# Skipping the empty lanes of a gather: an out-of-range index and a bound on layer one's indirect loads

## The chip, the cores and the metric

The kernel runs on one core of a Trainium2 chip. The metric is the device time of one execution in microseconds (us); for the kernel before, three runs gave a median of 1216.3 us (1215.48 to 1218.1). The engines are TensorE (PE in the profile, PEld for its weight loads), VectorE (DVE), ScalarE (ACT), GpSimd (POOL) and SyncE (SP, which here only issues transfers).

## The reference

Two graph layers over 8192 nodes with 128 features. The adjacency matrix is int32, 8192 x 8192 (268 MB), and each entry is 1 with probability 0.000488, which makes about 4 edges in a row and 512 in a tile of 128 rows.

```python
h = jnp.maximum(_layernorm(x, axis=-1), 0.0)
x = x + _L0_gnn_ref(h, adj, L0_gnn_W, L0_gnn_a)   # masked softmax attention over neighbours, elu
h = jnp.maximum(_layernorm(x, axis=-1), 0.0)
x = x + _L1_gnn_ref(h, adj, L1_gnn_Wq, L1_gnn_Wk) # cosine attention, 0.5 * prop + 0.5 * features
# layer one:  e = leaky_relu(h@W@a_src [i] + h@W@a_dst [j]);  softmax over j with adj > 0;  att @ (h@W)
# layer two:  softmax over j of cos(Kn[i], Qn[j]);  att @ features;  a row without an edge keeps its features
```

A row without any edge gets in layer one the mean over all nodes.

## The kernel before

A first stage (to about 60 us) normalises x, projects it by W, and writes a table `rows0` to DRAM: one row of 132 floats (528 bytes) for each node, behind a spare row 0 that holds the mean. The main loop then goes over 64 tiles of 128 rows, one tile a step, as a software pipeline in which each engine's step `s` works on several tiles at once (`s - 1` to `s - 8`, "lag" in the code):

- SP loads the tile's adjacency rows, 2 halves of 2 MB (L713), into a buffer of two tiles; a half is loaded again when PE and ACT have read the half of two tiles before. Behind the two loads it stores one finished tile of layer two's table `rows1` (L732, 66 KB).
- ACT sums the adjacency (L927, two instructions of 4096 columns a tile) to count the entries. At the head of its step it writes `row_out` (L948), and for that it first waits until the store of two steps before has landed.
- PE packs 16 columns into one word (L1043), and DVE finds the set bits and from them each edge's node.
- The edges of a tile are spread over 640 lanes, 5 chunks of 128 partitions. The lanes form two sides of 320: side 0 takes columns 0 to 4095 and has chunks 0 and 1 and partitions 0 to 63 of chunk 2; side 1 has the rest. The edges (some 256 a side) fill a side's lanes from its first; the lanes behind them have no edge. For these `node_1` is 0, so that they gather the spare row 0. A row with no edge at all takes one lane of its own with node 0.
- DVE (lag 3) writes `gather_at` (L1411); POOL (lag 4) issues 5 indirect loads, one for each chunk, that fetch 128 rows each from `rows0` into `G` (L809, called from L833, L839 and L842). Between the second and the third of them POOL computes `rs` (L836), which waits for DVE's `ve` (L1316); behind the fifth comes `invs` (L848). POOL runs in program order.
- DVE (lag 5) waits for the gathered rows at `z` (L1292). DVE, ACT and DVE turn them to weights, PE sums the rows by weight (L1098, `collected`). POOL's gathers wait for `collected` of two tiles before, since `G` has two buffers.

From step 42 on POOL also issues the first of layer two's gathers (`gather_left`, 60 of them before step 64), from `rows1` by `edge_node`, which this change leaves as it is. After the main loop and its drain (to about 880 us) layer two goes over the tiles again, and its gathers are paced by POOL.

All DMAs share 16 DMA engines. In the profile q1 are the transfers that SP issues and q0 are POOL's indirect ones.

Of the kernel before, what the change touches and what calls it, by code (L numbers as in the profile page):

```python
# [7 lines left out]
N = 8192  # L8
D = 128
P = 128  # L10
# [14 lines left out]
CHUNKS = 5  # L25
# [11 lines left out]
LANE = SLOTS + 4  # L37
# [5 lines left out]
SLOPE = 0.01  # L43
MASKED0 = 1e12
MASKED1 = 9e15

F32 = mybir.dt.float32
I32 = mybir.dt.int32
# [49 lines left out]
def build(nc, x, adj, w0, a0, wq, wk, out):  # L98
    ctx = ExitStack()
    with ctx:  # L100
# [85 lines left out]
        pick = sb("pick", [P, CHUNKS, SLOTS])  # L186
        picked = sb("picked", [P, CHUNKS, SLOTS])
        node_1 = sb("node_1", [P, CHUNKS])
        gather_at = sb("gather_at", [P, 2, CHUNKS], U32)
        edge_src = sb("edge_src", [P, 2, CHUNKS, 2])  # L190
        G = sb("G", [P, 2, CHUNKS, ROW])
# [89 lines left out]
        spread_ready = sem("spread_ready")  # L281
        spread_out = sem("spread_out")
        listed = sem("listed")
        gathered = [sem(f"gathered{p}") for p in range(2)]
        logit_ready = sem("logit_ready")
        weight_ready = sem("weight_ready")
# [472 lines left out]
        @block.gpsimd  # L759
        def _(pool):  # L760
            nc.gpsimd.memset(ident[:], 0.0).then_inc(consts, 1)
            nc.gpsimd.memset(ones[:], 1.0).then_inc(consts, 1)
            nc.gpsimd.memset(minus_half[:], -0.5).then_inc(consts, 1)
            nc.gpsimd.memset(stage[:], 1.0).then_inc(consts, 1)
            nc.gpsimd.memset(row_out[:], 1.0).then_inc(consts, 1)
            pool.wait_ge(consts, 5)
            nc.gpsimd.affine_select(out=ident[:], in_=ident[:], compare_op=ALU.not_equal, fill=1.0,
                                    base=0, pattern=[[-1, P]], channel_multiplier=1).then_inc(consts, 1)
            nc.gpsimd.memset(h0_sum[:], 0.0).then_inc(h0_added, 1)

            def rsqrt_var(g, par):
                after(pool, var_ready, g + 1)
                after(pool, h0_ready, g - 1)
                nc.gpsimd.tensor_tensor(rstd[:, par], ve[:, par], minus_half[:], ALU.pow) \
                    .then_inc(rstd_ready, 1)

            def add_h0(g, par):
                after(pool, h0_ready, g + 1)
                after(pool, h0_added, g + 1)
                nc.gpsimd.tensor_tensor(h0_sum[:], h0_sum[:], h0[:, par].rearrange("p k d -> p (k d)"),  # L780
                                        ALU.add).then_inc(h0_added, 1)

            def both(g, par):
                rsqrt_var(g, par)
                add_h0(g - 2, par)
            rsqrt_var(0, 0)
            rsqrt_var(1, 1)
            pairs(pool, 2, GROUPS, both)
            add_h0(GROUPS - 2, 0)
            add_h0(GROUPS - 1, 1)  # L790


            nc.gpsimd.affine_select(out=tri[:], in_=ones[:], compare_op=ALU.is_gt, fill=0.0,
                                    base=0, pattern=[[1, P]], channel_multiplier=-1).then_inc(sp_const, 1)

            def iota(tile, pattern, base, multiplier):
                nc.gpsimd.iota(tile, pattern, base=base, channel_multiplier=multiplier,
                               allow_small_or_imprecise_dtypes=True).then_inc(sp_const, 1)
            iota(lane[:], [[1, P]], 0, 0)
            iota(edge_mid[:], [[1, SIDE]], 0, 0)  # L800
            iota(slot_lane[:], [[-P, CHUNKS], [1, SLOTS]], 0, -1)
            iota(word_column[:], [[SEG, SEGS], [0, HITS]], 1 - LOWEST * WORDS, 0)
            for par in range(2):
                iota(row_info[:, par, LANE:LANE + 1], [[0, 1]], 1, 1)
            nc.gpsimd.memset(spare1[:, 0:D + 1], 0.0)
            nc.gpsimd.memset(spare1[:, D + 1:ROW], 1.0).then_inc(spare_ready, 1)

            def gather(rows, table, nodes, landed):
                nc.gpsimd.indirect_dma_start(  # L809
                    out=rows, out_offset=None, in_=table,  # L810
                    in_offset=bass.IndirectOffsetOnAxis(ap=nodes, axis=0)).then_inc(landed, 16)

            def gather_left(first, last):

                for k in range(first, last):
                    t, c, ph = k // LEFT, k % LEFT, k // LEFT % 4
                    if c == 0:
                        after(pool, l_gathered[ph], (t - ph) * (16 * LEFT // 4))
                    gather(GL[:, t, c], rows1[0:N // SIDES + 1, :], edge_node[:, t, c:c + 1], l_gathered[ph])

            first = 42

            def step(s, par):
                odd = 1 - par
                if isinstance(s, int) and s == 4:
                    pool.wait_ge(spare_stored, 32)
                    for p in range(2):
                        pool.wait_ge(stored0[p], 16 * GROUPS // 2)
                if due(s, 4):
                    after(pool, listed, s - 4 + 1)  # L830
                    after(pool, collected, s - 6 + 1)
                    for c in range(2):
                        gather(G[:, par, c], rows0, gather_at[:, par, c:c + 1], gathered[par])  # L833
                if due(s, 7):
                    after(pool, v_ready, s - 7 + 1)
                    nc.gpsimd.tensor_tensor(rs1[:, odd:odd + 1], ve1[:], minus_half[:, 0:1], ALU.pow) \  # L836
                        .then_inc(r_ready, 1)
                if due(s, 4):
                    gather(G[:, par, 2], rows0, gather_at[:, par, 2:3], gathered[par])  # L839
                if due(s, 4):  # L840
                    for c in range(3, CHUNKS):
                        gather(G[:, par, c], rows0, gather_at[:, par, c:c + 1], gathered[par])  # L842
                if isinstance(s, int) and first <= s < T:
                    done = LEFT * EARLY * (s - first) // (T - first)
                    gather_left(done, LEFT * EARLY * (s - first + 1) // (T - first))
                if due(s, 8):
                    after(pool, norms_kept, s - 8 + 1)
                    nc.gpsimd.tensor_tensor(invs[:, par], n2s[:, par], minus_half[:, 0:2],  # L848
                                            ALU.pow).then_inc(inv_ready, 1)
            for s in range(10):  # L850
                step(s, s % 2)
            pairs(pool, 10, first, step)
            for par in range(2):
                pool.wait_ge(stored1[par], 16 * T // 4)

            for s in range(first, T):
                step(s, s % 2)
            done = LEFT * EARLY

            pool.wait_ge(bits_ready, 2 * T)  # L860
            pool.wait_ge(halves_added, 2 * T)
            for s in range(T, T + LAGS):
                step(s, s % 2)
                gather_left(done, done + IN_DRAIN[s - T])
                done = done + IN_DRAIN[s - T]
            gather_left(done, LEFT * (EARLY + AHEAD))
            for par in range(2):
                pool.wait_ge(stored1[par], 16 * T // 2)
            pool.wait_ge(flag_ready, 1)
            with pool.If(pool.value_load(flag[0:1, 0:1]) != 0):  # L870
                general_gpsimd(pool)
            with pool.Else():
                def step_b(s, ph):
                    if due(s, 0):
                        after(pool, b_sum, s - 4 + 1)
                        for c in range(LEFT, CHUNKS):
                            gather(GR[:, ph, c - LEFT], rows1, edge_node[:, s, c:c + 1], b_gathered[ph])

                for s in range(T):
                    step_b(s, s % 4)  # L880
                    if s + EARLY + AHEAD < T:
                        gather_left(LEFT * (s + EARLY + AHEAD), LEFT * (s + EARLY + AHEAD + 1))
# [259 lines left out]
        def _(dve):  # L1142
# [125 lines left out]
            def step(s, par):  # L1268
# [61 lines left out]
                if lag(3):  # L1330
                    after(dve, spread_out, s - 3 + 1)
                    by_at = mark(nc.vector.tensor_tensor(first_by[:], by_edge[odd][:, :, FIRST:FIRST + SIDES],
                                                         side[:], ALU.mult))
                if lag(2):
                    chain.need(used_at)
                    count_at = mark(nc.vector.tensor_reduce(count[:, s - 2, 1:4:2], used[:], AX.X, ALU.add))
# [67 lines left out]
                if lag(3):  # L1404
# [3 lines left out]
                    nc.vector.tensor_scalar(edge_row[:, t, :], by_edge[odd][:, :, LANE], -1.0, None, ALU.add)  # L1408
                    chain.need(node_at)
                    nc.vector.tensor_scalar(edge_node[:, t, :], node_1[:], 0.0, float(N), ALU.max, ALU.min)  # L1410
                    nc.vector.tensor_scalar(gather_at[:, odd], node_1[:], 0.0, float(N), ALU.max, ALU.min) \  # L1411
                        .then_inc(listed, 1)
                if lag(1):
                    chain.need(rest_at)
                    power_at = mark(highest(2, rest[:, 1]))
# [119 lines left out]
```

## Time and profile before

| | |
|---|---|
| median of three runs | 1216.3 us |
| the profiled execution | 1216.73 us |
| its span | 1215.0 us |
| first stage | 0 to about 60 us |
| main loop (layer one, and the table of layer two) | about 60 to 880 us |
| layer two | about 880 to 1215 us |
| busy | PE 70%, DVE 69%, ACT 70%, POOL 62% |
| POOL's indirect DMAs | 640, half of them layer one's; 43.29 MB |

The span is the time from the first to the last instruction of the profiled execution; the execution's own time is 1.7 us more. A busy share over the whole span is an average over three stages with different limits, so the rows below are taken by stage. Inside the main loop a step repeats, and what one costs can be read from a few of them: where an engine sat idle, and what ended that.

### The profile page before, as it was taken

To read this page: it belongs to the slowest core of one execution; us is meant where nothing else is said; L and a number is where in the kernel's file an instruction comes from. 1 tells how busy PE (TensorE), PEld (TensorE's weight loads), DVE (VectorE), ACT (ScalarE), POOL (GpSimd) and SP (SyncE) were. 2 spreads that over 40 slices of the span, in tenths; PEclk is the share of its full clock that TensorE was granted. 3 is DMA by queue.
4 is the path that set the end of the run, shared out by engine and by line. 5 is a ranking of instruction groups with operands and counts; after the bars stand their busy time and mean duration, and the time that the engine had idled before them with its cause. 6 is when DMAs were issued, how large, how long until landed. Compare 5 with 4: busy or idle time off the path is not lost.

```text
span 1215.0 us, 19987 instructions
## 1 busy us (share of the span) xinstructions
PE 849.8 (70%) x4120; PEld 572.1 (47%) x4120; DVE 834.1 (69%) x5581; ACT 847.6 (70%) x1569; POOL 753.9 (62%) x820
## 2 busy tenths in 40 slices
PE   4657767768777776777777687777525676676675
PEld 3533434444444444444444344445315565566665
DVE  6866667877777776877676677777514444777776
ACT  4778878878888887888787787875214344676665
POOL 4533445555555555556677766777777777777774
PEclk9787878887787878787787778776556667899998
DMA  7988999999999999999999999992222233333332
GB/s 227 327 288 329 416 414 373 399 376 397 406 384 387 386 393 390 374 384 385 363 395 378 385 370 384 387 361 45 49 55 61 64 66 62 69 71 71 67 66 58
DMA packets 68718, 329.92 MB, mean 272 GB/s; under 512 B 14995, under 2 KB 39957, under 8 KB 52245
## 3 DMA queue, kind: packets, MB, share of 16 engines
q1 hardware_dynamic: 48148, 285.69, 59.6%
q0 software_dynamic: 20480, 43.29, 15.8%
q8 instruction: 25, 0.41, 0.1%
q14 instruction: 65, 0.52, 0.1%
HBM read 316.08 MB, written 12.85 MB: 271 GB/s over the span
## 4 chain that ended last, share of the span: by engine, by line
DMA 38%; POOL 22%; PE 12%; issue 11%; ACT 10%; DVE 5%; SPq 1%; POOLq 0%; ACTq 0%; DVEq 0%
DMA rows<-row_out 25%; POOL room L809 17%; ACT summed_half L927 8%; DMA G<-rows,gather_at 6%; PE bank L1043 5%; DMA room<-in_adj 3%; POOL G L809 3%; DMA rows<-room 2%; PE bank L1090 2%; DMA room<-rows,edge_node 2%; PE bank L1098 1%; PE bank L1135 1%; POOL rs L836 1%; SPq L713 1%; PE bank L1127 1%
## 5 line engine op out<-in xcount | busy, mean ns | idle before, releaser
L927 ACT ACTIVATE summed_half<-room 128x4096 uint8<-128x4096 int32 x128 | 461.7, 3607 | 8.5 <-DMA room<-in_adj 4.4
L809 POOL DMA_INDIRECT G<-rows,gather_at x320 | 311.1, 972 | 173.8 <-issue 84.3
L809 POOL DMA_INDIRECT room<-rows,edge_node x320 | 312.2, 976 | 96.4 <-issue 93.9
L1043 PE MATMUL bank<-room,planes 128*128 128x512 fp8e5 x1024 | 328.3, 475 | 0.0
L1043 PEld LDWEIGHTS bank<-room,planes 128*128 128x128 fp8e5 x1024 | 118.9, 117 | 187.4 <-issue 124.9
L1127 PE MATMUL bank<-H,away 128*128 (+1 forms) x640 | 105.0, 321 | 103.2 <-DVE away L1257 103.2
L1498 DVE CUSTOM_DVE_ANT_0 room<-bank,room 128x128 f32<-128x128 f32 x320 | 73.0, 287 | 115.5 <-DMA room<-rows,edge_node 106.8
L1127 PEld LDWEIGHTS bank<-H,away 128*128 128x128 f32 x640 | 91.5, 224 | 116.3 <-issue 89.2
L909 ACT ACTIVATE away<-edge_mid,neg_mid 128x320 f32<-128x320 f32 x256 | 127.9, 547 | 15.2 <-DVE neg_mid L1370 9.6
L948 ACT ACTIVATE row_out<-X,nm,rs 128x128 f32<-128x128 f32 x64 | 31.4, 491 | 126.0 <-DMA rows<-row_out 126.0
L1098 PEld LDWEIGHTS bank<-G,collect 128*128 128x128 f32 x640 | 96.7, 225 | 47.4 <-DVE collect L1264 37.1
L1098 PE MATMUL bank<-G,collect 128*128 128x130 f32 x640 | 98.3, 308 | 19.7 <-DVE collect L1264 19.6
L996 ACT ACTIVATE room<-room,weight 128x130 f32<-128x130 f32 (+1 forms) x320 | 101.0, 391 | 14.1 <-ACT weight L992 13.6
L1135 PE MATMUL bank<-room,collect 128*128 128x130 f32 x640 | 105.1, 322 | 7.5 <-ACT room L996 4.3
L848 POOL TENSOR_TENSOR invs<-n2s,minus_half 128x2 f32<-128x2 f32 x64 | 54.2, 846 | 83.6 <-DVE n2s L1419 82.5
L1264 DVE TENSOR_SCALAR collect<-lane,edge_row,weight 128x128 f32<-128x128 f32 x320 | 93.6, 355 | 14.0 <-ACT weight L959 11.7
L1135 PEld LDWEIGHTS bank<-room,collect 128*128 128x128 f32 x640 | 95.9, 232 | 15.0 <-issue 14.3
L992 ACT ACTIVATE weight<-logit 128x5 f32<-128x5 f32 x64 | 13.3, 208 | 124.6 <-DVE logit L1511 124.6
L1082 PE MATMUL bank<-ident,row_out 128*128 128x128 f32 x64 | 24.2, 379 | 107.8 <-ACT row_out L948 107.6
L1090 PE MATMUL bank<-wqk,h2T 128*128 128x384 f32 x128 | 91.9, 815 | 4.1 <-DVE h2T L1329 4.1
L1257 DVE TENSOR_SCALAR away<-away,reach 128x320 f32<-128x320 f32 x256 | 88.3, 385 | 3.6 <-ACT away L909 3.5
L1106 PEld LDWEIGHTS bank<-row_info,away 128*128 128x128 f32 x640 | 83.0, 196 | 10.9 <-DVE away L1257 0.9
(157 smaller groups left out, 1445.2 us busy)
## 6 DMA issues: line engine op xcount, KB each, us to landing
room<-in_adj SPq DMA_DIRECT2D x128, 2048.0 KB, 10.0
G<-rows,gather_at POOLq DMA_INDIRECT x320
room<-rows,edge_node POOLq DMA_INDIRECT x320, 2.7
rows<-room SPq DMA_DIRECT2D x16, 264.0 KB, 4.2
rows<-row_out SPq DMA_DIRECT2D x64, 66.0 KB, 13.3
out_rows<-hp SPq DMA_DIRECT2D x64, 64.0 KB
w0x<-in_w SPq DMA_DIRECT2D x1, 64.0 KB, 1.9
room<-in_wq SPq DMA_DIRECT2D x1, 64.0 KB, 1.8
```

What stands on the lines that cost most here:

```text
L809: nc.gpsimd.indirect_dma_start(out=rows, out_offset=None, in_=table, in_offset=bass.IndirectOffsetOnAxis(ap=nodes, axis=0)).then_inc(lande ...
L909: last = nc.scalar.activation(away[:, par, h * SIDE:(h + 1) * SIDE], edge_mid[:], ACT.Abs, bias=neg_mid[:, t, h:h + 1])
L927: nc.scalar.activation(summed_half[:], wide[:, par, h * HALF:(h + 1) * HALF], ACT.Copy, accum_out=entries[:, t, h:h + 1]).then_inc(halves_ ...
L996: last = nc.scalar.activation(GW[:, par, c, 0:D + 2], edges_of(s - 2, (ph - 2) % DEEP, c)[:, 0:D + 2], ACT.Copy, scale=weight[:, par, c:c ...
L1043: last = nc.tensor.matmul(words[par], planes[:, k], low_byte[:, par, k * WORDS:(k + 1) * WORDS], start=(k == 0), stop=(k == BITS - 1))
L1090: nc.tensor.matmul(qku[par], h2T[:], wqk[:].rearrange("p a d -> p (a d)"), start=True, stop=True).then_inc(q_ready, 1)
L1098: last = nc.tensor.matmul(agg[odd], collect[:, odd, c], G[:, odd, c, 0:D + 2], start=(c == 0), stop=(c == CHUNKS - 1))
L1106: last = nc.tensor.matmul(by_edge[par][:, c], spread[:, par, c * P:(c + 1) * P], row_info[:, par], start=True, stop=True)
L1127: last = nc.tensor.matmul(u_edge[odd][c], spread[:, odd, c * P:(c + 1) * P], H[:, s - 1, :], start=True, stop=True)
L1135: last = nc.tensor.matmul(agg[odd], collect[:, odd, c], GW[:, odd, c, 0:D + 2], start=(c == 0), stop=(c == CHUNKS - 1))
L1257: last = nc.vector.tensor_scalar(spread[:, par, h * SIDE:(h + 1) * SIDE], away[:, par, h * SIDE:(h + 1) * SIDE], reach[:, t, h:h + 1], Non ...
L1264: last = nc.vector.tensor_scalar(collect[:, par, c], lane[:], edge_row[:, t, c:c + 1], weight[:, par, c:c + 1], ALU.is_equal, ALU.mult)
```

## The change

The lanes without an edge are told apart by the column LANE of `by_edge`, which is the row number plus one, and 0 where no row owns the lane. For those `gather_at` becomes 16384 (plus node_1, which is 0 there), beyond the table's 8193 rows. Layer one's 320 gathers get a bound of N = 8192 and the mode in which an index beyond it is no error: the lane isn't fetched and keeps what it had. So that it holds finite numbers, `G` is cleared once at the start. The lane's weight in `collect` is zero either way. A row without an edge still fetches row 0. `edge_node`, and with it layer two's gathers, stay.

```diff
+            nc.gpsimd.memset(G[:], 0.0).then_inc(lanes_cleared, 1)
...
+            def gather_edges(par, c):
+
+                nc.gpsimd.indirect_dma_start(
+                    out=G[:, par, c], out_offset=None, in_=rows0,
+                    in_offset=bass.IndirectOffsetOnAxis(ap=gather_at[:, par, c:c + 1], axis=0),
+                    bounds_check=N, oob_is_err=False).then_inc(gathered[par], 16)
...
+                    pool.wait_ge(lanes_cleared, 1)
...
                     for c in range(2):
-                        gather(G[:, par, c], rows0, gather_at[:, par, c:c + 1], gathered[par])
+                        gather_edges(par, c)
...
+                    nc.vector.tensor_scalar(no_edge[:], by_edge[odd][:, :, LANE], 0.0, SKIPPED, ALU.is_equal,
+                                            ALU.mult)
...
-                    nc.vector.tensor_scalar(gather_at[:, odd], node_1[:], 0.0, float(N), ALU.max, ALU.min) \
-                        .then_inc(listed, 1)
+                    nc.vector.scalar_tensor_tensor(gather_at[:, odd], node_1[:], 0.0, no_edge[:], ALU.max,
+                                                   ALU.add).then_inc(listed, 1)
```

On DVE the order of a step in the middle of the loop, at the new instruction, is this before:

```order
L1325 TENSOR_SCALAR logit<-lg 128x5
L1329 COPY h2T<-bank 128x128
L1332 TENSOR_TENSOR first_by<-bank,side 128x10
L1336 TENSOR_REDUCE count<-used 128x2
L1208 MAX top<-bank 128x8 x2
```

And this now:

```order
L1337 TENSOR_SCALAR logit<-lg 128x5
L1341 COPY h2T<-bank 128x128
L1344 TENSOR_TENSOR first_by<-bank,side 128x10
L1346 TENSOR_SCALAR no_edge<-bank 128x5
L1350 TENSOR_REDUCE count<-used 128x2
L1220 MAX top<-bank 128x8 x2
```

One instruction of 5 columns came in behind `first_by`; all else keeps its place. POOL has one memset more at its start, PE, ACT and SP have the same rows as before.

## Rows read from the trace of the kernel before

**Rows 1.** Busy time by stretch: length; PE, PEld, DVE, ACT, POOL; clock; DMA share; GB/s

```profile
100.00:150.00 50.00, 36.18 (x166) 20.75 (x164) 34.05 (x249) 41.40 (x40) 22.57 (x25) 0.76 1.01 406
...
600.00:700.00 100.00, 74.62 (x328) 44.08 (x327) 71.61 (x518) 78.83 (x121) 71.71 (x78) 0.79 1.00 382
...
870.00:1000.00 130.00, 71.14 (x317) 62.04 (x318) 53.78 (x304) 46.67 (x144) 97.56 (x105) 0.62 0.27 59
```

**Rows 2.** DMA queues from 200 to 500 us: packets, MB, share of 16 engines

```profile
q1 hardware_dynamic: 10913, 108.17, 88.3%
q0 software_dynamic: 4040, 8.56, 11.6%
```

**Rows 3.** DMA queues from 500 to 800 us

```profile
q1 hardware_dynamic: 10377, 102.44, 84.9%
q0 software_dynamic: 5479, 11.58, 15.0%
```

**Rows 4.** DMA queues, one tile's five gathers, 388.5 to 398.6 us

```profile
q1 hardware_dynamic: 392, 3.88, 93.7%
q0 software_dynamic: 160, 0.34, 8.9%
```

**Rows 5.** DMA queues, next tile, gathers one and two, 402.2 to 405.05 us

```profile
q0 software_dynamic: 62, 0.14, 13.3%
```

**Rows 6.** DMA queues, same tile, gathers three to five, 405.05 to 411.1 us

```profile
q0 software_dynamic: 98, 0.20, 25.2%
```

**Rows 7.** Line L948 on ACT, from 140 to 554 us, then 554 to 820 us

```profile
L948 ACT ACTIVATE row_out<-X,nm,rs x34: 480/493/493, 146.6 to 544.0; 128x128 f32<-128x128 f32 x34
  DMA rows<-row_out: 66.5, 32
...
L948 ACT ACTIVATE row_out<-X,nm,rs x21: 492/492/493, 557.1 to 808.6; 128x128 f32<-128x128 f32 x21
  DMA rows<-row_out: 56.7, 21
```

**Rows 8.** Timeline of DVE, start, length, then what ended its idle time

```profile
399.16 0.17 DVE L1292 TENSOR_TENSOR z<-edge_src,G 128x5 f32<-128x5 f32 x1
...
401.05 0.16 DVE L1332 TENSOR_TENSOR first_by<-bank,side 128x10 f32<-128x10 f32 x1
401.12 0.18 DVE L1336 TENSOR_REDUCE count<-used 128x2 f32<-128x32 f32 x1
...
411.36 0.17 DVE L1292 TENSOR_TENSOR z<-edge_src,G 128x5 f32<-128x5 f32 x1 [1.24 <-DMA G<-rows,gather_at]
...
423.05 0.16 DVE L1292 TENSOR_TENSOR z<-edge_src,G 128x5 f32<-128x5 f32 x1
```

**Rows 9.** Timeline of POOL, the same steps

```profile
400.39 0.56 POOL L836 TENSOR_TENSOR rs<-ve,minus_half 128x1 f32<-128x1 f32 x1
401.14 1.00 POOL L809 DMA_INDIRECT G<-rows,gather_at  x1 [0.18 <-issue]
...
403.69 0.95 POOL L809 DMA_INDIRECT G<-rows,gather_at  x1 [0.31 <-issue]
...
415.90 0.95 POOL L809 DMA_INDIRECT G<-rows,gather_at  x1 [0.30 <-issue]
```

**Rows 10.** POOL's groups from 560 to 820 us: busy, mean ns, idle before

```profile
L809 POOL DMA_INDIRECT G<-rows,gather_at x103 | 100.3, 974 | 43.4 <-issue 24.5 <-PE bank L1098 18.9
...
L848 POOL TENSOR_TENSOR invs<-n2s,minus_half 128x2 f32<-128x2 f32 x21 | 17.4, 828 | 5.8 <-DVE n2s L1419 5.0
L836 POOL TENSOR_TENSOR rs<-ve,minus_half 128x1 f32<-128x1 f32 x20 | 11.4, 570 | 9.1 <-DVE ve L1316 8.9
```

**Rows 11.** Timeline of POOL at the start of the program

```profile
1.14 0.98 POOL L764 MEMSET room<- 128x1056 f32 x1
...
11.52 1.04 POOL L774 TENSOR_TENSOR rstd<-ve,minus_half 128x4 f32<-128x4 f32 x1 [8.15 <-DVE ve L1194]
```

More of the change, by code:

```diff
@@ L45 @@
 MASKED1 = 9e15
+SKIPPED = 16384.0
 F32 = mybir.dt.float32
@@ L188, in build @@
         node_1 = sb("node_1", [P, CHUNKS])
+        no_edge = sb("no_edge", [P, CHUNKS])
         gather_at = sb("gather_at", [P, 2, CHUNKS], U32)
@@ L283, in build @@
         listed = sem("listed")
+        lanes_cleared = sem("lanes_cleared")
         gathered = [sem(f"gathered{p}") for p in range(2)]
@@ L838, in step @@
                 if due(s, 4):
-                    gather(G[:, par, 2], rows0, gather_at[:, par, 2:3], gathered[par])
+                    gather_edges(par, 2)
                 if due(s, 4):
                     for c in range(3, CHUNKS):
-                        gather(G[:, par, c], rows0, gather_at[:, par, c:c + 1], gathered[par])
+                        gather_edges(par, c)
                 if isinstance(s, int) and first <= s < T:
```

## The prediction

> **What bounds the kernel now.** I read the busy times by stretch first. In the main loop the DMA engines are busy all the time, share 1.01 at 406 GB/s near 100 us and 1.00 at 382 GB/s near 650 us, while DVE, ACT, PE and POOL lie between 45% and 83% [rows 1]. After 870 us DMA falls to 0.27, and POOL is at 98 us of 130. So layer one's gathers compete for a full resource, and layer two's stage is POOL's own and isn't touched. The line of ACT that waits for a store says the same: before 34 steps ACT sat 66.5 us idle at L948, before 21 later ones 56.7 us, always for the store that SP queues behind the tile's two loads [rows 7]. The same rows give the step's length: (544.0 - 146.6) / 33 = 12.04 us in the first part, (808.6 - 557.1) / 20 = 12.58 us in the second, where POOL also gathers for layer two.
>
> Next, what the gathers take of the DMA engines. From 200 to 500 us q0 holds 11.6% of 300 us, 34.8 us, in 300 / 12.04 = 24.9 steps: 1.40 us of every engine per step [rows 2]. From 500 to 800 us it is 15.0%, 45 us in 23.9 steps: 1.88 us for 5 gathers and 2.7 of layer two's [rows 3].
>
> Last, two neighbouring tiles. One tile's five gathers (160 packets, 0.34 MB) took 8.9% of 10.1 us, 0.90 us of every engine or 0.18 us a gather, and the SP queue next to them 93.7% [rows 4]. The next tile's first two took 13.3% of 2.85 us, 0.38 us, the same 0.19 us each [rows 5]. Its last three took 25.2% of 6.05 us, 1.52 us, or 0.51 us each [rows 6]. The bytes are the same. What differs between the two halves of this tile is where the empty lanes are: chunks 0 and 1 have none, while half of chunk 2 and half of chunk 4 are empty (side 0's 64 last lanes, side 1's 64 last lanes), and these 128 descriptors all read the same 528 bytes of DRAM. My reading is that reads of one row get in each other's way, and sometimes (rows 4 show a tile without it) not. That is an inference: the trace has no address.
>
> **The change part by part.**
>
> *Rows not fetched.* 640 lanes less 512 edges is 128, 20% of layer one's descriptors. At the undisturbed price, 0.90 us a tile [rows 4], that is 0.18 us of every DMA engine per step. Both halves of the engines get the same share if an engine serves fixed partitions, as one half of each of two chunks goes.
>
> *The stalls on the shared row.* If they go with the empty lanes, a tile's gathers cost 0.8 x 0.90 = 0.72 us instead of 1.40, which is 0.68 us a step (the 0.18 included). In the second part the 2.7 gathers of layer two cost 0.49 at the same price, so 1.88 becomes 0.72 + 0.49 = 1.21, 0.67 us less. SP's own packets suffer too: 102.44 MB in 84.9% of 300 us is 402 GB/s of its busy time from 500 to 800 us, 408 in the part before, 410 beside the undisturbed tile [rows 2 to 4]. A step's 4.26 MB takes 10.39 us at 410, 10.44 at 408 and 10.60 at 402; that is 0.05 and 0.21 us more to gain. The bounds of this term: 0 below if an empty lane costs what it did; above 1.0 us a step, which is what the disturbed tile pays over the undisturbed one (0.38 + 1.52 - 0.90).
>
> *Is it on the path?* The DMA is saturated, so work taken from it is time, up to the next limit. One is the loop of gather and `rs`: z at 399.16, `rs` at 400.39, third gather issued at 401.14, fifth ended at 404.64, and the next z at 411.36 after 1.24 us of idling for that gather [rows 8, 9]. That is 5.5 us of POOL and DVE and 6.7 us of landing, 12.2 us. In the step behind it the fifth gather ended at 416.85 and z stood at 423.05 without idling, 6.2 us at most, so the loop was 11.7 us. It gives way as landings get shorter, and without the stalls I take 11.2 to 11.7. The other is POOL in the second part: of 260 us it waited for other engines only 18.9 + 5.0 + 8.9 = 32.8 us [rows 10], so it needs 227 us for 20.7 steps, 11.0 us each. ACT needs 12.04 - 66.5 / 34 = 10.1 us. The new step is 12.04 - 0.73 = 11.3 in the first part and 12.58 - 0.88 = 11.7 in the second, above all three.
>
> *The instruction added on DVE.* Small instructions follow each other there at 0.07 us (401.05 and 401.12) and last 0.16 [rows 8]. 64 of them are 4.5 us, at most 10. They stand behind `ve`, so they aren't in the loop above; they delay `count` and with it PE's packing and the reload. The full DMA queue covers that. If the cover went, 4.5 us would be lost. The changed form of `gather_at` costs nothing: the same 5 columns, one instruction for one.
>
> *The memset of G.* 1320 columns at the 0.98 us of 1056 is 1.2 us, in the 8.15 us in which POOL idles before 11.52 us [rows 11]. Nothing.
>
> *POOL's price of a bounded gather.* The trace shows none. An unbounded one is 0.97 us [rows 10]. Below: as a fifth fewer descriptors could be written, 0.1 us cheaper. Above: a whole further pass over 128 partitions, for which `rs` with its 0.57 us is the nearest row. I take no change, by the row of the same instruction; the upper end is a rival.
>
> **Sum.** Steps with gathers up to step 41: 38 x 0.73 = 28 us. Steps 42 to 63: 22 x 0.88 = 19 us. Drain and layer two: 0. Together 47 us; I take 1 off for the DVE instructions where the queue doesn't cover them. 1216.7 - 46 = 1171 us against the profiled execution, whose time stands 0.4 us above the median.
>
> **The rivals.**
>
> *A: the stalls stay.* The row is then not their cause (the tile of rows 4 read it as often and had none), but the load on DRAM of the moment, and only the bytes go: 60 x 0.18 = 11 us, 1206 us. Against it: the two gathers of the same tile without empty lanes ran undisturbed [rows 5].
>
> *B: the landing doesn't shrink.* The loop then holds the step, and DMA gets gaps instead. For it: z idled 1.24 us for a gather whose tile was disturbed, and the loop and the DMA are nearly equally long. Against it: 11.7 us in the step behind. It gives 12.04 and 12.58 as now, 1216 us. The same time comes out if a lane beyond the bound is only moved to another fixed address and still read. The Trainium skill (DMA: Bandwidth & Descriptors, Anatomy of one DMA) gives a DMA from GpSimd as about 2.0 us fixed plus its bytes at 436 GB/s; by it a fifth less of 67.6 KB shortens a landing by an estimated 0.03 us, which is this rival. The trace doesn't agree with it on the size of a landing, 6.2 to 6.7 us [rows 8, 9], so most of it is queueing, which can shrink.
>
> *C: slower, by POOL.* Suppose that the bound costs POOL 0.4 us a gather (under the 0.57 above). The loop holds three gathers: with an undisturbed 11.3 it becomes 12.5, 0.5 above now, 38 x 0.5 = 19 us. In the second part five of them bring POOL's 11.0 to 13.0, 0.4 above now, 22 x 0.4 = 9 us. In the drain, where POOL is the bound, some 20 gathers cost 8 us. 1217 + 36 = 1253 us; at 0.57 it would be near 1295. It decides from about 0.25 us in the first part ((12.04 - 11.3) / 3) and 0.32 in the second ((12.58 - 11.0) / 5). For it: POOL would have to look at each index, and what it does for a skipped one isn't known. The Trainium skill (DMA: Bandwidth & Descriptors, SWDGE vs HWDGE vs iDMA) says that software on GpSimd computes each descriptor of such a DMA, which is why a test for each row could show at all; no row here shows one. Against it: 0.97 us for 128 descriptors leaves 8 ns a descriptor, and one comparison is small beside that.
>
> **How the numbers follow.** The forecast 0.56, with its own range 1152 to 1192 (1.0 us a step is 60 us; 0.4 us is 24). A 0.16, B 0.14, C 0.13, and 0.01 for anything else. Of this kernel a run can tell about 0.2%, 2.4 us. Faster: forecast and A, 0.73. Same: B with the rest, 0.14. Slower: C, 0.13. The range has to take in B, or more than 0.2 would be left out: 1154 to 1218 us. It leaves out C and a little of the forecast's lower end.
>
> **What the changed profile would show.** q0's share from 200 to 500 us at some 6.5% instead of 11.6, and its bytes down by a fifth. If the share falls by a fifth only, A is right. L948's distance 11.3 and 11.7 us with less idling before it, and the DMA share still near 1.00; a share of 0.93 with steps of 12 us would be B. The bounded gather's mean on POOL at 0.97 us; at 1.2 or more it is C. Layer two's stretch should be as long as before, some 335 us. The prediction is wrong if the skipped lanes' packets stay in the queue's count and time, or if the steps don't shorten with them.

## The result: 1185.4 us, faster, by two thirds of what was forecast

The changed kernel takes 1185.43 us in the median (1184.89 to 1189.06, four runs) beside 1217.2 us before: ratio 0.9738, 95% interval [0.9708, 0.9768], or some 32 us. The forecast was 1171 us in a range of 1154 to 1218, so sign and range held; 46 us were forecast and 32 came. The profiled execution has a span of 1184.2 us, 30.8 us less than before.

The busy times by stretch of the changed kernel (length; PE, PEld, DVE, ACT, POOL; clock; DMA share; GB/s), to be held against [rows 1]:

```profile
100.00:150.00 50.00, 37.80 (x173) 21.42 (x172) 36.52 (x271) 43.22 (x40) 24.76 (x26) 0.77 1.01 415
200.00:500.00 300.00, 237.06 (x1078) 139.92 (x1078) 237.14 (x1737) 260.27 (x394) 172.70 (x185) 0.83 0.99 397
600.00:700.00 100.00, 78.33 (x334) 45.24 (x335) 76.70 (x556) 82.53 (x123) 76.16 (x82) 0.78 1.00 391
```

The main loop is still full of DMA (0.99 to 1.01), at 391 instead of 382 GB/s near 650 us. Its queues from 200 to 500 us, then from 500 to 800 us (packets, MB, share of 16 engines), to be held against [rows 2, 3]:

```profile
q1 hardware_dynamic: 11291, 111.52, 91.9%
q0 software_dynamic: 4201, 7.21, 6.7%
...
q1 hardware_dynamic: 10779, 104.18, 86.0%
q0 software_dynamic: 5960, 10.91, 10.9%
```

The number of q0's packets hasn't fallen (4201 against 4040, in a stretch that holds one tile more), but the bytes and above all the time have: 11.6% of the engines became 6.7%. Of the prediction's sign of being wrong, that the skipped lanes' packets stay in the queue's count and time, the count came true and the time didn't. Line z of DVE gives the step (the times are the first and last start), and the line of the store wait answers [rows 7]:

```profile
L1304 DVE TENSOR_TENSOR z<-edge_src,G x39: 154/169/171, 146.6 to 586.9; 128x5 f32<-128x5 f32 x39
L1304 DVE TENSOR_TENSOR z<-edge_src,G x17: 152/169/170, 599.7 to 791.5; 128x5 f32<-128x5 f32 x17
L1304 DVE TENSOR_TENSOR z<-edge_src,G x64: 152/169/171, 115.3 to 840.4; 128x5 f32<-128x5 f32 x64
L960 ACT ACTIVATE row_out<-X,nm,rs 128x128 f32<-128x128 f32 x64 | 31.4, 491 | 96.4 <-DMA rows<-row_out 96.4
```

The same line of the kernel before:

```profile
L1292 DVE TENSOR_TENSOR z<-edge_src,G x39: 152/169/203, 147.7 to 606.0; 128x5 f32<-128x5 f32 x39
L1292 DVE TENSOR_TENSOR z<-edge_src,G x17: 150/168/220, 619.5 to 818.7; 128x5 f32<-128x5 f32 x17
L1292 DVE TENSOR_TENSOR z<-edge_src,G x64: 150/168/220, 115.6 to 868.7; 128x5 f32<-128x5 f32 x64
```

From the fourth tile's z to the 42nd's it took 458.3 us and takes 440.3: 18.0 us, 0.47 a step (12.06 to 11.59). The step from the 42nd z to the 59th went from (818.7 - 606.0) / 17 = 12.51 us to (791.5 - 586.9) / 17 = 12.04. From the 42nd to the last z it took 262.7 and takes 253.5: 9.2 us. After the last z, 346.3 became 343.8 us, and 1.1 us came ahead of the fourth. That adds up to the 30.8 us.

### The profile page after: what moved, and what is told of

Read it like the earlier page. It is cut to its first block, busy times and chain, and to the rows that moved or that the text cites. A ratio compares the mean times of both kernels' runs of the same rounds, so it can differ in the third digit from the quotient of the medians.

```text
span 1184.2 us, 20372 instructions
## 1 busy us (share of the span) xinstructions
PE 842.2 (71%) x4120; PEld 567.9 (48%) x4120; DVE 840.0 (71%) x5645; ACT 848.5 (72%) x1569; POOL 770.1 (65%) x821
## 4 chain that ended last, share of the span: by engine, by line
DMA 32%; PE 21%; POOL 20%; issue 12%; DVE 7%; ACT 6%; SPq 1%; POOLq 0%; DVEq 0%; ACTq 0%
DMA rows<-row_out 26%; POOL room L813 17%; PE bank L1055 10%; ACT summed_half L939 3%; PE bank L1110 3%; PE bank L1102 2%; DMA room<-rows,edge_node 2%; POOL G L819 2%; DMA G<-rows,gather_at 2%; DMA room<-in_adj 1%; PE bank L1147 1%; DMA rows<-room 1%; PE bank L1139 1%; DVE top L1220 1%; PE bank L1098 1%
## 5 line engine op out<-in xcount | busy, mean ns | idle before, releaser
L819 POOL DMA_INDIRECT G<-rows,gather_at x320 | 329.3, 1029 | 167.0 <-issue 112.6
L1139 PEld LDWEIGHTS bank<-H,away 128*128 128x128 f32 x640 | 91.5, 223 | 115.8 <-issue 88.4
L921 ACT ACTIVATE away<-edge_mid,neg_mid 128x320 f32<-128x320 f32 x256 | 127.9, 547 | 17.2 <-DVE neg_mid L1384 9.2
L1110 PE MATMUL bank<-G,collect 128*128 128x130 f32 x640 | 100.9, 313 | 23.9 <-DVE collect L1276 23.8
L1147 PEld LDWEIGHTS bank<-room,collect 128*128 128x128 f32 x640 | 95.5, 231 | 13.4 <-issue 11.2
L1102 PE MATMUL bank<-wqk,h2T 128*128 128x384 f32 x128 | 85.8, 765 | 2.9 <-DVE h2T L1341 2.9
L1098 PE MATMUL bank<-count,tri 128*128 128x2 f32 x128 | 31.0, 312 | 79.5 <-DVE count L1358 79.5
```

What stands on the lines that cost most here:

```text
L819: nc.gpsimd.indirect_dma_start(out=G[:, par, c], out_offset=None, in_=rows0, in_offset=bass.IndirectOffsetOnAxis(ap=gather_at[:, par, c:c ...
L921: last = nc.scalar.activation(away[:, par, h * SIDE:(h + 1) * SIDE], edge_mid[:], ACT.Abs, bias=neg_mid[:, t, h:h + 1])
L1102: nc.tensor.matmul(qku[par], h2T[:], wqk[:].rearrange("p a d -> p (a d)"), start=True, stop=True).then_inc(q_ready, 1)
L1110: last = nc.tensor.matmul(agg[odd], collect[:, odd, c], G[:, odd, c, 0:D + 2], start=(c == 0), stop=(c == CHUNKS - 1))
L1139: last = nc.tensor.matmul(u_edge[odd][c], spread[:, odd, c * P:(c + 1) * P], H[:, s - 1, :], start=True, stop=True)
L1147: last = nc.tensor.matmul(agg[odd], collect[:, odd, c], GW[:, odd, c, 0:D + 2], start=(c == 0), stop=(c == CHUNKS - 1))
```

## The experiments

Each ratio is to the kernel before on the same chip.

**1. The bound without a skipped lane.** `-SKIPPED = 16384.0`, `+SKIPPED = 0.0`.

> The changed kernel with SKIPPED = 0: the bound on layer one's gathers, the memset and DVE's added instruction stay, but an empty lane gets index 0 again and is fetched. Theory (the gain is the shared row's stalls plus the bytes, the bound itself costs POOL 0.06 us a gather): no gain left, 1217 to 1223 us; q0 from 200 to 500 us at 11 to 12%, the bounded gather's mean at 1.03 us. Rival 1 (POOL's price is for skipped rows, not for the bound): the mean goes back to 0.97 us. Rival 2 (DVE's instruction or the changed timing gives part of the gain): 1205 us or less.

1221.4 us, ratio 1.0026 [0.9991, 1.0061]: nothing of the gain is left. POOL's group in the kernel before and in this one (busy us, mean ns):

```profile
L809 POOL DMA_INDIRECT G<-rows,gather_at x320 | 311.1, 972 | 173.8 <-issue 84.3
...
L819 POOL DMA_INDIRECT G<-rows,gather_at x320 | 328.5, 1027 | 171.4 <-issue 112.4
```

1027 ns against the 972 of the unbounded form (974 in [rows 10]), and 1029 in the changed kernel: the bound itself costs POOL 0.055 us, whether a lane is skipped or not. In layer one this hides. Rivals 1 and 2 fall.

**2. Different rows for the empty lanes, no bound.**

```diff
-                    nc.vector.tensor_scalar(no_edge[:], by_edge[odd][:, :, LANE], 0.0, SKIPPED, ALU.is_equal,
-                                            ALU.mult)
+            iota(other_row[:], [[17, CHUNKS]], 1, 61)
...
+                    nc.vector.scalar_tensor_tensor(no_edge[:], by_edge[odd][:, :, LANE], 0.0, other_row[:],
+                                                   ALU.is_equal, ALU.mult)
```

> No bound, all 128 lanes of a chunk are fetched, but an empty lane's index is 1 + 61 x partition + 17 x chunk instead of 0, so that the empty lanes read different rows. Theory (reads of one shared row stall each other): the stalls go and the bytes stay; q0 from 200 to 500 us at about 8% (0.18 us a gather, 0.9 us a step), and of the 32 us gained some two thirds, 1192 to 1200 us. Rival A (the stalls come from the load on DRAM, and the gain from the bytes): 1215 to 1220 us with q0 at 11 to 12%.

1195.45 us, ratio 0.9846 [0.9807, 0.9886]. Its queues from 200 to 500 us:

```profile
q1 hardware_dynamic: 11162, 109.67, 90.8%
q0 software_dynamic: 4136, 8.73, 7.9%
```

The bytes are those of before (8.73 MB, in a few per cent more tiles), and q0's time is down from 11.6 to 7.9%. That is 0.93 us a step (7.9% of 300 us in 25.5 steps) where it was 1.40. Of the gain of 32 us, some 20 come from this alone. What is gone is the stalls, and all that changed is which rows the empty lanes read.

**3. One other shared row, no bound.** `SKIPPED = 4097.0`, the gathers unbounded.

> No bound, an empty lane reads row 4097, one and the same for all but another than row 0. Theory (sharing is what hurts, whichever the row): as before, 1215 to 1220 us, q0 at 11 to 12%. Rival (row 0's own place in DRAM, next to nothing else's, is slow): as with distinct rows, 1192 to 1200 us. DVE's added instruction is in this kernel too, so against the kernel before it bounds that one's price.

1217.5 us, ratio 1.0032 [1.0, 1.0063], and q0 from 200 to 500 us:

```profile
q0 software_dynamic: 4002, 8.46, 10.9%
```

So it isn't row 0's place; sharing is enough. Rival A of the prediction has no account of experiment 2.

**4. No row at all.** `is_equal` becomes `is_ge`, and G is cleared to 1.0.

> Every lane's index is beyond the bound (is_ge for is_equal), G is set to 1.0 once: no row of layer one is fetched, and layer one's sums are left out that way. Theory (the SP queue's own packets keep a pace of about 404 GB/s whatever the gathers do, 10.4 us a step, and DMA is the bound): steps of 10.8 to 11.0 us, another 0.6 to 0.75 us off each of 60, 1140 to 1150 us. Rival 1 (the loop of landing, z, ve and rs is the bound in the changed kernel): the landings hardly get shorter without bytes, steps stay at 11.4, 1175 us or more, with the DMA share at 0.95 or less. Rival 2 (the gathers' stalls were what slowed SP's packets): SP's queue at 410 GB/s or more, 1130 to 1140 us.

1153.8 us, ratio 0.9501 [0.9454, 0.9548], between the ranges of the theory and of rival 1, nearer the theory's. Its queues from 200 to 500 us, and z:

```profile
q1 hardware_dynamic: 11951, 117.22, 96.7%
q0 software_dynamic: 4386, 0.08, 1.1%
...
L1304 DVE TENSOR_TENSOR z<-edge_src,G x39: 152/169/170, 144.8 to 564.7; 128x5 f32<-128x5 f32 x39
L1304 DVE TENSOR_TENSOR z<-edge_src,G x17: 155/160/170, 577.1 to 760.6; 128x5 f32<-128x5 f32 x17
```

A step is (564.7 - 144.8) / 38 = 11.05 us, where 10.8 to 11.0 was expected. Three things are in these rows. A skipped lane isn't quite nothing: 4386 packets remain, and 0.08 MB over half of them and their 8 lanes is about 4 bytes a lane (an estimate that takes the other half of the packets to carry no rows), for 1.1% of the engines or 0.12 us a step. SP's own packets run at 117.22 MB in 96.7% of 300 us, 404 GB/s, with hardly a gathered byte beside them; rival 2, and the gain in SP's pace that the prediction had counted on, fall. And DMA remains the bound: 0.66 us a step of gathering removed (0.78 less 0.12) made the step 0.54 us shorter.

**5. z behind ve.** In the changed kernel DVE's wait for the gathered rows moves down:

```diff
-                if lag(5):
-                    after(dve, gathered[odd], (s - 5 - odd) * (8 * CHUNKS) + 16 * CHUNKS)
-                    z_at = mark(nc.vector.tensor_tensor(z[:], edge_src[:, odd, :, 0], G[:, odd, :, D], ALU.add))
...
                         .then_inc(v_ready, 1)
+                if lag(5):
+                    after(dve, gathered[odd], (s - 5 - odd) * (8 * CHUNKS) + 16 * CHUNKS)
+                    z_at = mark(nc.vector.tensor_tensor(z[:], edge_src[:, odd, :, 0], G[:, odd, :, D], ALU.add))
```

> The changed kernel with DVE's wait for the gathered rows (z) moved behind ve, so that rs on POOL, and with it the third to fifth gather of the next tile, no longer wait for the landing of the fifth gather before. lz, lg and logit move with it. Theory (the DMA's gaps of about 0.1 us a step come from this loop): 0.05 to 0.15 us a step less, 1176 to 1183 us, and DMA share 1.00. Rival (DMA alone sets the step and the gaps are ends of queues): 1184 to 1187 us, no change.

1189.0 us, ratio 0.9783 [0.9743, 0.9822], no gain. Over these 39 tiles DVE now idles 4.8 us for the gathers instead of 19.5, and the step is as long ((589.3 - 146.4) / 38 = 11.66 us):

```profile
L1323 DVE TENSOR_TENSOR z<-edge_src,G x39: 153/158/215, 146.4 to 589.3; 128x5 f32<-128x5 f32 x39
  DMA G<-rows,gather_at: 4.8, 9
```

So the loop of landing, z, ve and rs doesn't hold the step. My theory of the DMA's small gaps falls.

**6. Different rows in layer two too**, unbounded, on top of the changed kernel (`edge_node` from `node_1` plus 1 + 31 x partition + 17 x chunk in the empty lanes).

> The changed kernel, and layer two's empty lanes read different rows (1 + 31 x partition + 17 x chunk) instead of row 0, without a bound. Theory (layer two is paced by POOL's 1.27 us for each gather, and its DMA share is 0.3, so stalls there are hidden): 1183 to 1187 us. Rival (the shared row lengthens layer two's landings and through them the steps): 1165 to 1178 us, with layer two's stretch shorter by 8 us or more. If layer two's gathers in the last third of layer one stall as well, up to 5 us come from there.

1205.5 us, ratio 0.9913 [0.9886, 0.9941]: 20 us slower than the changed kernel. Neither side had that. The time after the last `row_out` grew from 326.7 to 343.9 us (spans 1184.2 and 1203.3 less 857.5 and 859.4). POOL and DVE of this kernel near 1000 us:

```profile
1001.11 0.95 POOL L816 DMA_INDIRECT room<-rows,edge_node  x1 [0.30 <-issue]
1002.36 1.49 POOL L816 DMA_INDIRECT room<-rows,edge_node  x1 [0.30 <-issue]
1004.15 0.95 POOL L816 DMA_INDIRECT room<-rows,edge_node  x1 [0.30 <-issue]
...
1002.21 0.82 DVE L1502 TENSOR_TENSOR collect<-lane,edge_row 128x640 f32<-128x640 f32 x1
1006.91 0.29 DVE L1518 CUSTOM_DVE_ANT_0 room<-bank,room 128x128 f32<-128x128 f32 x1 [3.81 <-DMA room<-rows,edge_node]
```

And of the changed kernel:

```profile
1000.49 0.95 POOL L813 DMA_INDIRECT room<-rows,edge_node  x1 [0.30 <-issue]
1001.74 0.95 POOL L813 DMA_INDIRECT room<-rows,edge_node  x1 [0.30 <-issue]
...
1000.84 0.81 DVE L1496 TENSOR_TENSOR collect<-lane,edge_row 128x640 f32<-128x640 f32 x1
1004.71 0.29 DVE L1512 CUSTOM_DVE_ANT_0 room<-bank,room 128x128 f32<-128x128 f32 x1 [2.99 <-DMA room<-rows,edge_node]
```

In the slow kernel DVE's collect, with two operands from SBUF, starts just ahead of one of POOL's gathers, and that gather takes 1.49 us. In the changed kernel collect starts when a gather is already under way, and none of these is long. From 870 us to the end, 39 of the 241 gathers take more than 1.15 us here, and 3 of 240 in the changed kernel; all of them began while collect ran. What the gathers take beyond 0.95 us each adds up to 20.4 us here and 2.8 us there, and as POOL paces layer two, that difference of 17.6 us is the 17.2 us lost.

What put the two together is the landing. A tile's third gather of its own starts at 1001.74 in the changed kernel, and DVE's first instruction on the tile's rows at 1004.71, 2.97 us later; here the two are at 1004.15 and 1006.91, 2.76 us apart. Over the tiles in which DVE waited, the medians are 3.0 to 3.05 us and 2.7 to 2.8. With different rows the rows land 0.2 to 0.3 us sooner, and DVE's step, collect with it, moves against POOL's gathers by that much. This is read from the traces; no run moved the landing alone.

**7. Layer two's chunks 2 to 4 skipped by a bound** (192 gathers), on top of the changed kernel.

> The changed kernel, and chunks 2 to 4 of layer two are gathered with the bound as well (192 gathers), their empty lanes skipped. Theory (where POOL is the bound its price per bounded gather shows in full, 0.06 us each): 192 x 0.06 = 11.5 us slower than the changed kernel, 1195 to 1198 us. Rival (fewer bytes land sooner and the steps follow the landings): 1175 to 1182 us.

1209.5 us, ratio 0.9942 [0.9915, 0.997], 24 us slower than the changed kernel where 11.5 was expected. POOL's two groups from 900 to 1150 us:

```profile
L889 POOL DMA_INDIRECT room<-rows,edge_node x149 | 162.4, 1090 | 45.4 <-issue 39.6 <-PE bank L1150 5.8
L813 POOL DMA_INDIRECT room<-rows,edge_node x34 | 32.5, 957 | 10.4 <-issue 7.3 <-PE bank L1150 3.0
```

The bound accounts for about 10 us: the 192 bounded gathers have a median of 1.00 us where the unbounded have 0.95. The rest is the collision of experiment 6 again: 41 of them take more than 1.15 us (39 began under collect, the other two under DVE's `away`), and what they all take beyond 1.00 us adds up to 15.6 us, against the 2.8 us of the changed kernel. So the theory's price holds and its sum doesn't.

**8. The changed kernel without DVE's added instruction.**

```diff
-                    nc.vector.scalar_tensor_tensor(gather_at[:, odd], node_1[:], 0.0, no_edge[:], ALU.max,
-                                                   ALU.add).then_inc(listed, 1)
+                    chain.need(row_at)
+                    nc.vector.scalar_tensor_tensor(gather_at[:, odd], edge_row[:, t, :], -SKIPPED, node_1[:],
+                                                   ALU.mult, ALU.max).then_inc(listed, 1)
```

> The changed kernel without DVE's added instruction: gather_at comes in one instruction from edge_row, which is -1 in an empty lane, as the larger of -16384 x edge_row and node_1 (with a wait for edge_row on DVE's own chain). The lanes skipped are the same. Theory (DVE's added instruction delays count and through it the reloads, and opens the DMA's gaps of 0.1 us a step, which the changed kernel and all its variants show and the kernel before doesn't): 0.06 to 0.1 us a step back, 1179 to 1183 us. Rival (the gaps have nothing to do with it): 1184 to 1187 us.

1186.8 us, ratio 0.9773 [0.9733, 0.9813]. No gain.

**9. DVE's added instruction alone:** the kernel before with the `no_edge` line, its result unused.

> The kernel before with DVE's added instruction alone; its result isn't used. Theory: 3 to 5 us slower than before, 1219 to 1221 us, and gaps of about 0.1 us a step. Rival: within 2 us of before.

1213.8 us, ratio 1.0 [0.9971, 1.0028]. It costs nothing that shows (the interval is 3.4 us either way), where this experiment's theory had 3 to 5 us. My second theory of the gaps falls with 8 and 9.

**10. Experiment 6 with collect ahead of away.**

> The kernel with different rows for layer two's empty lanes, with DVE's order in layer two changed: collect (two operands from SBUF, 0.8 us) ahead of away, so 0.7 us earlier in the step. Theory (a gather of POOL that starts while collect runs takes 1.49 instead of 0.95 us, and it is the earlier landing that put the two together): with collect elsewhere in POOL's grid the long gathers mostly go, layer two's stretch is back at 327 us, 1184 to 1190 us. Rival (gathering different rows costs POOL or the landings by itself): 1200 to 1206 us as with the order unchanged.

1271.1 us, ratio 1.0472 [1.0414, 1.053], outside both. The edit brought a wait of its own: collect waits for PE's sums, and put first it holds up `away`, which PE waits for. DVE's waits from 900 to 1150 us:

```profile
DVE denc L1495 <- PE bank L1150: 60.2, 28, 3.3
DVE room L1518 <- DMA room<-rows,edge_node: 58.6, 19, 4.0
```

The time therefore tells nothing about the collision, but the trace does:

```profile
1009.70 1.23 POOL L816 DMA_INDIRECT room<-rows,edge_node  x1 [0.30 <-issue]
...
1009.30 0.81 DVE L1499 TENSOR_TENSOR collect<-lane,edge_row 128x640 f32<-128x640 f32 x1
```

Collect has another place in DVE's order, and still each of the 44 gathers over 1.15 us from 870 us on began while it ran and ended some 0.82 us after its end (here 1010.93 against 1010.11).

**11. Experiment 6 with collect split.**

```diff
-                        nc.vector.tensor_tensor(
-                            collect[:, odd], lane[:].unsqueeze(1).broadcast_to([P, CHUNKS, P]),
-                            edge_row[:, s - 3, :].unsqueeze(2).broadcast_to([P, CHUNKS, P]), ALU.is_equal) \
-                            .then_inc(b_collect, 1)
+                        for c in range(CHUNKS):
+                            last = nc.vector.tensor_scalar(collect[:, odd, c], lane[:], edge_row[:, s - 3, c:c + 1],
+                                                           None, ALU.is_equal)
+                        last.then_inc(b_collect, 1)
```

> The kernel with different rows for layer two's empty lanes (1205.5 us), its order unchanged; layer two's collect is made by five tensor_scalar of one SBUF operand (128 columns each) in place of one tensor_tensor of two (640 columns). Theory (what made one gather a tile take 1.49 us on POOL was a collect with two operands from SBUF running when it started): no gathers of 1.49 us are left, or hardly any, layer two's stretch from the last row_out to the end falls from 344 to 325 to 332 us, 1184 to 1192 us. Rival (different rows cost by themselves, in POOL's descriptors or in landings): long gathers or 344 us stay, 1200 us or more.

1183.9 us (1183.31 to 1187.27), ratio 0.9724 [0.9687, 0.976]. The 20 us are back. POOL and DVE near 1000 us, and POOL's group from 900 to 1150 us:

```profile
1001.18 0.95 POOL L816 DMA_INDIRECT room<-rows,edge_node  x1 [0.31 <-issue]
1002.43 0.94 POOL L816 DMA_INDIRECT room<-rows,edge_node  x1 [0.30 <-issue]
...
1001.03 1.14 DVE L1503 TENSOR_SCALAR collect<-lane,edge_row 128x128 f32<-128x128 f32 x5
...
L816 POOL DMA_INDIRECT room<-rows,edge_node x200 | 189.3, 946 | 61.0 <-issue 59.8 <-PE bank L1150 1.2
```

The same group in experiment 6:

```profile
L816 POOL DMA_INDIRECT room<-rows,edge_node x187 | 194.0, 1037 | 57.1 <-issue 56.4 <-PE bank L1150 0.6
```

The gather at 1001.18 starts while the five instructions run, in the place where 1.49 us was paid, and takes 0.95. The mean is 946 ns where experiment 6 had 1037, and none of layer two's 241 gathers from 870 us on takes more than 1.15 us, though the rows are the different ones. So the 20 us were the collision with the one long collect, and not the different rows.

The split changed two things, the number of operands from SBUF and the length of each instruction (0.81 us to some 0.2), and the theory named the first. The traces speak for the second. In the changed kernel DVE's `away`, two instructions of one tile and one column, holds up a gather as well:

```profile
1013.01 1.04 POOL L813 DMA_INDIRECT room<-rows,edge_node  x1 [0.30 <-issue]
...
1012.55 0.67 DVE L1269 TENSOR_SCALAR away<-away,reach 128x320 f32<-128x320 f32 x2
```

This gather began under the second `away` and ended at 1014.05, 0.83 us after it (1013.22), the same distance as behind collect; others took up to 1.13 us. A gather of 0.95 us hides the first 0.13 us of such a wait, so by this estimate an instruction of 0.2 us adds 0.1 us at most (the largest seen here under a split collect is 1.04 us). A collect of two operands in short pieces wasn't run.

**12. The split alone, on the changed kernel.**

> The changed kernel with the same split of layer two's collect. Theory: it had next to no long gathers (2 of 231), POOL's 1.25 us a gather paces layer two already, so 1183 to 1188 us, the same. Rival (DVE's step is on the path and the five instructions are longer than the one): slower by 0.3 us for each of 64 tiles, 1200 us or more.

1185.8 us, ratio 0.9731 [0.9695, 0.9767]: the same as the changed kernel, which has hardly a collision. Experiment 11 has the lowest median of all, but its interval lies on that of the changed kernel; it isn't told from it.

## Why the prediction was right, and what it missed

*What bounds the kernel.* Right: the DMA share stays at 0.99 to 1.00, and taking gathers away shortens the step by some four fifths of their time (experiment 4).

*The stalls on the shared row.* It was called an inference there, and experiments 2 and 3 show it. Of the gain some 20 us are the sharing and some 12 the bytes and the rest. The price without stalls, read from one tile as 0.90 us [rows 4], was 0.93 in experiment 2. q0's price fell in the first part from 1.40 to 0.78 us a step (20.1 us in 25.9 steps; forecast 0.72), and in the second from 1.88 to 1.31 (32.7 us in 24.9 steps; forecast 1.21). So this term gave 0.62 and 0.57 us a step where 0.68 and 0.67 were set. Part of the difference is the packet that a skipped lane still leaves, 0.12 us a step when all are skipped (experiment 4), some 0.02 for a fifth of them.

*SP's own pace.* This is the step that failed. I had counted 0.05 and 0.21 us a step for SP's packets running at 410 GB/s once the stalls were gone. They run at 111.52 MB in 91.9% of 300 us, 404 GB/s, against 408 before, and in the second part at 404 against 402; with no rows gathered it is 404 too, and in experiments 1 and 3, which read one shared row as the kernel before did, 405 and 404. The one undisturbed tile of [rows 4] was no sample of what they would do. The kernel with the added instruction alone, as fast as the kernel before, had 106.85 MB in 88.4% of 300 us, 403 GB/s: the 408 was one execution's and not the kernel's, and a difference of 1% between two stretches can't carry a term.

*The two limits behind DMA.* The loop was set at 11.2 to 11.7 us, and the step landed at 11.59; but experiment 5 took the loop away and the step stayed, so the nearness was chance. POOL in the second part is nearer than forecast (11.0 us a step): from 590 to 790 us it waited for other engines only 11.4 us,

```profile
POOL G L819 <- PE bank L1110: 8.4, 5, 2.2
POOL rs L848 <- DVE ve L1328: 1.6, 2, 1.2
POOL room L813 <- PE bank L1110: 0.9, 3, 0.3
POOL invs L860 <- DVE n2s L1433: 0.5, 2, 0.3
```

which leaves 188.6 us for 200 / 12.04 = 16.6 steps, 11.4 us each. Most of the 0.4 us more is the bound, put at nothing in the prediction: 5 x 0.055 = 0.28 us a step. With all rows skipped the second part's step is (760.6 - 577.1) / 16 = 11.5 us while the first part's is 11.05. So the forecast for the second part, 11.7, lay almost on POOL's floor and had no room for anything else.

*The sum.* The first part gave 18.0 us for 28, the second 9.2 for 19, ahead and after 3.6 for 0. Of the ten missing in the first part, 0.06 us a step are q0's price, 0.14 SP's pace (0.05 not gained, 0.09 lost) and 0.1 the DMA's share of 0.99. The last two differ by as much between executions of kernels of equal time (experiment 9 had the pace of 403 GB/s, experiment 1 a share of 0.99 with no lane skipped), and why the share isn't 1.00 stays open: neither the loop (5) nor DVE's instruction (8, 9) is it. Of the ten missing in the second part, 0.10 us a step are q0's price and 0.16 SP's pace (404 where 410 was counted on); how much of the rest is POOL wasn't tried by itself.

*DVE's instruction and the memset.* The first was put at 1 us, which experiment 9 can't tell from nothing; the memset took 1.19 us at 3.3 us, while POOL had no other work.

*The rivals.* A fell with experiments 2 and 3, B with the result: the landings shrank, and z idled 30.2 us in all instead of 48.4. C was right in kind and wrong in size: a bounded gather does cost POOL 0.055 us more, a seventh of what C had supposed. Layer one hides it in the main; where POOL is the bound it shows, as about 10 of experiment 7's 24 us.

*Layer two.* "As long as before" held for the change itself. The prediction didn't see that this holds only as long as layer two's rows land when they do (experiment 6).

## What to carry to other kernels

Padding lanes of a gather that all read the same row can cost more than their bytes: here a third of the time that the DMA engines spent on five gathers (11.6% of 300 us against 7.9%). Point them at different rows first, which costs no bound, and skip them where DMA is the bound and GpSimd isn't. Then look at every stage again: in layer two the different rows cost 20 us until collect was split. A term taken from the pace of one stretch of one execution needs a second execution before it enters a sum.

## What the runs showed of the hardware

Where about 128 of a tile's 640 descriptors read one and the same row of 528 bytes, the five gathers took 1.40 us of every DMA engine (experiment 1 again 1.40); where each read another row, 0.93. With row 4097 shared instead of row 0 it was 1.32. So sharing cost 0.4 to 0.5 us a tile beyond the bytes. A lane beyond the bound isn't free but nearly: the packets stay, and with all 640 lanes skipped they took 0.12 us a step.

A gather that GpSimd starts while VectorE's collect (two operands from SBUF, 0.82 us) runs takes up to 1.57 us instead of 0.95, most often 1.45 to 1.49. It ended 0.82 us after collect's end (1003.85 against 1003.03), and so, within 0.01 us, did all 51 in experiment 6 that began with 0.2 us or more of collect to come. In the changed kernel a gather that began in the second `away`, a tensor_scalar with one tile and one column from SBUF, with more than 0.13 us of it to come ended 0.80 to 0.83 us after it and took up to 1.13. A gather that began under `room<-bank,room` (0.28 us, one operand in PSUM) never took more than 0.99 where it was unbounded.

The Trainium skill (SBUF — State Buffer, Who interferes with whom) says that a DVE instruction with two SBUF inputs contends with a GpSimd instruction that reads SBUF. For collect the trace agrees with that rule, if the gather counts as such an instruction, as its indices lie in SBUF; but `away` has one tile as input and held the gather too, so two inputs aren't the condition here. The same section takes a tensor_tensor not to hold up the writing of descriptors; where that is read as leaving gathers alone, the measurement of experiments 6 and 11 decides otherwise.

Whether the two meet depends on when a transfer lands: rows that landed 0.2 to 0.3 us sooner made layer two 17 us slower. An engine that is not the bottleneck can still be moved into the bottleneck's way.
